# First graph layer: the output weights are applied to h1 ahead of the aggregation, blocks come out finished and are normalized and routed one by one

## The edit

- First layer: `h1 @ Wap[lower half]` (called g0 here) is computed per block of rows, straight as rows, and that is what is split and aggregated. The turning of h1 falls away. One accumulation per block (`message`) adds the image part, `h1 @ Wap[upper half]` and the aggregation, so that a block is finished as soon as its own accumulation ends.
- The image context is computed transposed and multiplied by the lower half of Wap (`img_out`); bim and bap ride in it as one more row.
- The edge counts are cast by ScalarE per block of 1536 x 128 (VectorE before), and the degree sums run per block.
- Normalization, turning and routing go in groups of 2, 2, 2, 2, 2, 1 and 1 blocks, stored per block from ScalarE's queue; the choice of experts runs by groups, the last one over 4 blocks.
- The first normalization comes ahead of the constants and takes its square root on ScalarE; x is loaded ahead of the edges; the zeroing of the counts is GpSimd's first work.
- The experts' weights are loaded at other points: 6 MB at the end of the aggregation, 1.5 MB after the router.
- Expert stage: the second chunk's hidden product comes ahead of a wait. w_self is loaded after the first half of the experts' rows has come back.
- End of the second layer: pairs of blocks, the last two singly with their root on VectorE, the byte operations in groups of 4, 4, 2 and 2.

```diff
-    GROUPS = ((0, 3), (3, 6), (6, 9), (9, 11), (11, 12))
+    GROUPS = ((0, 2), (2, 4), (4, 6), (6, 8), (8, 10), (10, 11), (11, 12))
...
-    L1_GROUPS = ((0, 3), (3, 6), (6, 9), (9, 11), (11, 12))
-    HB = 9
+    ALU_GROUPS = ((0, 4), (4, 8), (8, 10), (10, 12))
+    HB = 8
...
-            sp.dma_start(src_i, src).then_inc(edges_in, 16)
-            sp.dma_start(dst_i, dst).then_inc(edges_in, 16)
             for g in range(XG):
                 sp.dma_start(x_sb[:, g * GB:(g + 1) * GB, :], xb_dram[:, g * GB:(g + 1) * GB, :]).then_inc(x_in[g], 16)
             sp.dma_start(wf_sb, wf.rearrange("(k p) n -> p k n", p=P)).then_inc(attw_in, 16)
+            sp.dma_start(src_i, src).then_inc(edges_in, 16)
+            sp.dma_start(dst_i, dst).then_inc(edges_in, 16)
...
+            sp.wait_ge(cf_used, NB)
+            sp.dma_start(w1v[:, w1_cut:NE - 1], w1d[:, w1_cut:NE - 1]).then_inc(w1_in, 16)
+            sp.dma_start(w2v, w2d).then_inc(w2_in, 16)
             sp.dma_start(b1_row, b1.partition_broadcast(P)).then_inc(ffn_rows_in, 16)
-            sp.wait_ge(xf_out, 16 * len(GROUPS))
+            sp.wait_ge(router_ps, len(GROUPS))
+            for i in range(XR):
+                sp.wait_ge(xf_out[i], 16 * NB // XR)
+            sp.dma_start(w1v[:, 0:w1_cut], w1d[:, 0:w1_cut]).then_inc(w1_in, 16)
...
+            sp.wait_ge(y_top_in[NB // 2 - 1], 16 * TOPK)
             sp.dma_start(ws_sb, w_self.rearrange("(k p) n -> p k n", p=P)).then_inc(l1w_in, 16)
...
-            for k in range(KI):
-                last = mm(ps[0:R, 6, :], img_sb[:, k, :], wim_sb[:, k, :], start=(k == 0), stop=(k == KI - 1))
+            for m in range(DC):
+                for k in range(KI):
+                    last = mm(ps[:, 6, m * R:(m + 1) * R], wim_sb[:, k, m * P:(m + 1) * P], img_sb[:, k, :],
+                              start=(k == 0), stop=(k == KI - 1))
...
+            for k in range(DC):
+                last = mm(ps[0:RA, 6, :], ctx_T[:, k, :], wap_sb[:, k, :], start=(k == 0), stop=(k == DC - 1))
+            last.then_inc(img_out_ps, 1)
...
-            def turn_h1(j):
-                pe.wait_ge(h1_sb, DC * (j + 1))
-                for b in range(j * JB, (j + 1) * JB):
-                    bank = ps[:, 6 + (TR_H1 + b) % 2, :]
-                    turn(TR_H1 + b, [(bank[:, c * P:(c + 1) * P], hT[:, c, b * P:(b + 1) * P]) for c in range(DC)])
...
+            for b in range(NB):
+                pe.wait_ge(h1_sb, DC * (b // JB + 1))
+                if b < 4:
+                    pe.wait_ge(h1_sb, DC * (NJ - 1) + b + 1)
+                else:
+                    pe.wait_ge(lo_ready, b - 3)
+                for k in range(DC):
+                    last = mm(ps[:, 2 + b % 4, :], hT[:, k, b * P:(b + 1) * P], wap_sb[:, k, :], start=(k == 0),
+                              stop=(k == DC - 1))
+                last.then_inc(g0_ps, 1)
...
+            def message(d):
+
+                bank = ps[:, d % 4, :]
+                if d >= 4:
+                    pe.wait_ge(out_read, d - 3)
+                mm(bank, attT[0:RA, d * P:(d + 1) * P], img_out[0:RA, :], start=True, stop=False)
+                for k in range(DC):
+                    mm(bank, hT[:, k, d * P:(d + 1) * P], wap_sb[:, DC + k, :], start=False, stop=False)
+                pe.wait_ge(cf_ready, d + 1)
+                for b in range(NB):
...
+                    mm(bank, cf[d % 2][:, b, :], rows_hi[:, b, :], start=False, stop=False)
+                    last = mm(bank, cf[d % 2][:, b, :], rows_lo[0][:, b, :], start=False, stop=(b == NB - 1))
+                last.then_inc(out_ps, 1)
...
-            pe.wait_ge(agg_sb, DC * NJ)
-            for b in range(NB):
-                if b >= 4:
-                    pe.wait_ge(out_read, b - 3)
-                for k in range(2 * DC):
-                    rows = xT[:, k, b * P:(b + 1) * P] if k < DC else hT[:, k - DC, b * P:(b + 1) * P]
-                    last = mm(ps[:, b % 4, :], rows, wap_sb[:, k, :], start=(k == 0), stop=(k == 2 * DC - 1))
-                last.then_inc(out_ps, 1)
...
+            for d in range(NB):
+                message(d)
+                degree_row(d)
+                if d >= 1:
+                    degree_column(d - 1)
+                if d >= 2 and d % 2 == 0:
+                    turn_group(d - 2, d)
+                if d >= 3 and d % 2 == 1:
+                    route_group(d - 3, d - 1)
+            degree_column(NB - 1)
+            for b in (NB - 2, NB - 1):
+                turn_group(b, b + 1)
+                route_group(b, b + 1)
...
             gate_beta(10, NB)
+            pe.wait_ge(beta_read, 8)
+            hidden(1, 1, None)
+            turn_tokens(2, 2, 0, 1)
+            expert_out(0, 0, None)
             pe.wait_ge(beta_read, NB)
-            expert_step(0, 1, 0)
+            turn_hidden(1, 1, None)
...
+            for g, (g0, g1) in enumerate(GROUPS):
+                for b in range(g0, g1):
...
+                    v.scalar_tensor_tensor(out=x_sb[:, b, :], in0=ps[:, b % 4, :], scalar=0.0, in1=x_sb[:, b, :],
+                                           op0=ALU.max, op1=ALU.add).then_inc(out_read, 1)
+                    dve.wait_ge(out_read, b + 1)
+                row_norms(g0, g1)
+                if 1 <= g <= 4:
+                    choose_group(*GROUPS[g - 1])
+            choose_group(GROUPS[4][0], NB)
...
+            b = NB - 2
+            link(sum_block(b))
+            relu_pair(b - 2)
+            row_scales(b, b + 1)
+            relu_last(b)
+            alu_group(*ALU_GROUPS[1])
+            link(sum_block(b + 1))
+            row_scales(b + 1, b + 2)
+            relu_last(b + 1)
+            alu_group(*ALU_GROUPS[2])
+            alu_group(*ALU_GROUPS[3])
```

More of the change, by code:

```diff
@@ L166, in gnn_moe_kernel @@
         cfb = [work_r[:, a:a + NB * P].rearrange("p (b n) -> p b n", b=NB) for a in (3584, 3584 + NB * P)]
-        deg_row = work[:, 0:512]
+        cf = [work_r[:, a:a + NB * P].rearrange("p (b n) -> p b n", b=NB) for a in (5120, 2048)]
+        deg_row = work[:, 0:3 * P]
         hot = work[:, 1024:1024 + NB * 48].rearrange("p (b c) -> p b c", b=NB)
@@ L283, in gnn_moe_kernel @@
         l1w_in = sem("l1w_in")
-        xf_out = sem("xf_out")
+        xf_out = [sem(f"xf_out{i}") for i in range(XR)]
+        img_out_zero = sem("img_out_zero")
+        img_out_ps = sem("img_out_ps")
+        img_out_ready = sem("img_out_ready")
+        g0_ps = sem("g0_ps")
+        deg_ps = sem("deg_ps")
+        logits_read = sem("logits_read")
         consts_ready = sem("consts_ready")
@@ L506, in gather @@
                     pool.wait_ge(tok_ready, 2)
-                    pool.wait_ge(xf_out, 16 * len(GROUPS))
+                    for i in range(XR):
+                        pool.wait_ge(xf_out[i], 16 * NB // XR)
                 if j >= XS:
@@ L686, in _ @@
             pe.wait_ge(gnnw_in, 96)
+            pe.wait_ge(img_ctx_ready, 2)
+            for k in range(DC):
+                last = mm(ps[0:RA, 6, :], ctx_T[:, k, :], wap_sb[:, k, :], start=(k == 0), stop=(k == DC - 1))
+            last.then_inc(img_out_ps, 1)
             pe.wait_ge(win_bank_free, EG + 4)
[L688 to L696, removed]
@@ L698, in turn_h1 @@
-            def turn_h1(j):
-                pe.wait_ge(h1_sb, DC * (j + 1))
-                for b in range(j * JB, (j + 1) * JB):
-                    bank = ps[:, 6 + (TR_H1 + b) % 2, :]
-                    turn(TR_H1 + b, [(bank[:, c * P:(c + 1) * P], hT[:, c, b * P:(b + 1) * P]) for c in range(DC)])
-            h1_span(0, 0, DC)
-            h1_span(1, 0, DC)
+            for t in range(DC * NJ):
+                j, m = t // DC, t % DC
+                if t >= 4:
+                    pe.wait_ge(h1_sb, t - 3)
+                for k in range(DC):
+                    last = mm(ps[:, 2 + t % 4, :], wn_sb[:, k, m * P:(m + 1) * P], xT[:, k, j * 512:(j + 1) * 512],
+                              start=(k == 0), stop=(k == DC - 1))
+                last.then_inc(h1_ps, 1)
@@ L707, in _ @@
             pe.wait_ge(over_flag, 1)
             mm(ps[:, 1, 0:1], ones_bf[:], over_bf[:], start=True, stop=True).then_inc(over_ps, 1)
[L709 to L713, removed]
             pe.wait_ge(att_ready, 1)
+            pe.wait_ge(img_out_ready, 1)
             for j in range(NJ):
-                bank = ps[0:R, 6 + (TR_ATT + j) % 2, :]
-                turn(TR_ATT + j, [(bank[:, i * P:(i + 1) * P], att[:, j * JB + i, :]) for i in range(JB)])
+                bank = ps[0:RA, 6 + (TR_ATT + j) % 2, :]
+                turn(TR_ATT + j, [(bank[:, i * P:(i + 1) * P], att_all[:, j * JB + i, :]) for i in range(JB)])
@@ L723, in _ @@
             n_over = pe.value_load(over[0:1, 0:1], min_val=0, max_val=P)
[L725 to L736, removed]
@@ L774, in _ @@
-            pe.wait_ge(tr_sb, TR_ATT + NJ)
-            pe.wait_ge(ones_r_ready, 1)
-            aggregate()
+            def message(d):
[3 more added lines that the diff above has]
```

(155 more changed lines are left out.)

358 lines of the change are left out of this document (141 added, 217 removed).

## The computation

```python
# x: 1536 x 512, 49152 edges (src, dst), dst sorted
x = x + L0_gnn(layernorm(x))
x = x + L0_ffn(layernorm(x))          # 8 experts, top 2 of the router's logits
x = x + L1_gnn(layernorm(x))
x = x + L1_alu(layernorm(x))          # byte shifts on one-hot columns, output columns 128 to 159

def L0_gnn(h):
    att = softmax(tanh(h @ Wf + bf + img @ Wi + bi) @ Wa + ba)   # over 36 image rows
    h1 = h @ Wn + bn
    neigh = segment_sum(h1[src], dst)
    msg = neigh + (att @ img) @ Wim + bim
    return relu(concatenate([msg, h1], 1) @ Wap + bap)

def L1_gnn(h):
    agg = segment_sum(h[src], dst) / max(in_degree, 1)
    return relu(layernorm(h @ w_self.T + agg @ w_neigh.T + bias) * gamma + beta)
```

## The kernel as it stood

| | |
|---|---|
| median of three runs | 856.14 us |
| the profiled execution | 854.85 us |
| its span in the trace | 853.0 us |
| TensorE (PE) busy | 714.5 us (84%) |
| VectorE (DVE) busy | 496.3 us (58%) |
| ScalarE (ACT) busy | 275.0 us (32%) |
| GpSimd (POOL) busy | 169.7 us (20%) |
| chain that ended last | PE 62%, DVE 17%, issue 11%, DVEq 7%, ACT 3%, POOL 1% |
| output product L798, PE matmul x192 | 85.4 us busy |
| aggregation L766 and L767, PE matmul x144 each | 57.6 and 56.9 us busy |

### Its profile

How to read it: one execution, slowest core, us unless ns; L and a number is a source line. 1 busy time by engine, 2 the same in 40 slices (tenths; PEclk the granted TensorE clock), 3 DMA queues, 4 the chain that set the end, 5 groups by cost and what they waited for, 6 DMA issues and landing times.

```text
span 853.0 us, 10781 instructions
## 1 busy us (share of the span) xinstructions
PE 714.5 (84%) x3124; PEld 409.4 (48%) x3125; DVE 496.3 (58%) x1295; ACT 275.0 (32%) x359; POOL 169.7 (20%) x153
## 2 busy tenths in 40 slices
PE   0998888887988999999996589999980899999940
PEld 0452333333446777544555356666650445666630
DVE  7317999997822121054245656766772871277787
ACT  2528988881232101102112122222220451232321
POOL 5000000000000000000000337777756500031321
PEclk9989999999999999999996589999995899999985
DMA  9500000000003000300109713324327600001110
GB/s 305 204 1 1 1 1 2 1 1 3 0 1 99 1 2 1 131 18 37 38 37 341 300 35 114 121 101 123 114 71 279 176 0 1 1 1 38 38 38 37
DMA packets 29661, 59.97 MB, mean 70 GB/s; under 512 B 3408, under 2 KB 9424, under 8 KB 29232
## 3 DMA queue, kind: packets, MB, share of 16 engines
q1 hardware_dynamic: 25216, 44.94, 14.5%
q0 software_dynamic: 4400, 14.42, 5.7%
HBM read 44.93 MB, written 14.42 MB: 70 GB/s over the span
## 4 chain that ended last, share of the span: by engine, by line
PE 62%; DVE 17%; issue 11%; DVEq 7%; ACT 3%; POOL 1%; POOLq 0%
PE ps L798 10%; PE ps L871 6%; DVEq L1265 5%; PE ps L694 5%; PE ps L889 5%; PE ps L928 5%; PE ps L766 4%; PE ps L942 4%; PE ps L767 4%; PE ps L602 3%; DVE counts L1269 3%; PE ps L960 3%; PE ps L959 3%; PE ps L570 3%; DVE arena L1259 2%
## 5 line engine op out<-in xcount | busy, mean ns | idle before, releaser
L511 POOL DMA_INDIRECT work<-tokens_dram,tok x24 | 23.7, 989 | 476.8 <-DVE tok L1503 468.4
L1020 ACT ACTIVATE arena<-arena,img_bias 128x1536 f32<-128x1536 f32 x72 | 111.2, 1574 | 17.0 <-PE ps L629 15.3
L798 PE MATMUL ps<-arena 128*128 128x512 f32 x192 | 85.4, 603 | 1.2 <-ACT arena L1063 0.8
L641 PE MATMUL ps<-arena 128*128 128x288 bf16 x384 | 65.0, 290 | 18.0 <-DVE counts L1269 16.7
L570 PE MATMUL ps<-ident,arena 128*128 128x128 f32 x192 | 30.9, 302 | 52.5 <-issue 26.6
L871 PE MATMUL ps<-arena,work 128*128 x248 | 64.5, 405 | 10.1 <-issue 7.0
L641 PEld LDWEIGHTS ps<-arena 128*128 128x128 bf16 x384 | 30.3, 97 | 78.8 <-DVE arena L1259 39.6
L1259 DVE TENSOR_TENSOR arena<-arena,win 128x2304 bf16<-128x2304 int16 x48 | 64.8, 1351 | 0.0
L629 PE MATMUL ps<-arena,work 128*32 128x384 f32 x576 | 61.4, 498 | 0.2 <-DVE loose L1287 0.2
L959 PE MATMUL ps<-rows_hi,work_r 128*128 128x512 f32 x144 | 60.5, 420 | 0.0
L889 PE MATMUL ps<-arena,work 128*128 x124 | 58.6, 595 | 0.6 <-ACT work L1090 0.6
(11 more groups left out here) (240 smaller groups left out, 1141.0 us busy)
## 6 DMA issues: line engine op xcount, KB each, us to landing
expert_rows_dram<-work SPq DMA_DIRECT2D x31, 256.0 KB, 2.0
arena<-in_x_dram SPq DMA_DIRECT2D x6, 1024.0 KB, 9.2
arena<-in_w_dram SPq DMA_DIRECT2D x1, 3072.0 KB, 17.5
tokens_dram<-arena SPq DMA_DIRECT2D x3, 768.0 KB, 3.5
out_dram<-arena SPq DMA_DIRECT2D x3, 768.0 KB, 3.5
arena<-in_wim_dram SPq DMA_DIRECT2D x1, 2048.0 KB, 13.3
arena<-in_wap_dram SPq DMA_DIRECT2D x1, 2048.0 KB, 14.4
arena<-in_w_dram SPq DMA_DIRECT2D x1, 2048.0 KB, 8.4
```

The lines of the kernel that those rows point to most:

```text
L641: last = mm(ps[:, 2 + (q // GC) % 4, 0:WW], oh_lo[pair % 4][:, a, :, c], oh_win[pair % 4][:, a, :, c], start=(q % GC == 0), stop=(q % GC = ...
L798: last = mm(ps[:, b % 4, :], rows, wap_sb[:, k, :], start=(k == 0), stop=(k == 2 * DC - 1))
L1020: nc.scalar.activation(tanh_t[u][:, m, :], node_proj[:, m, :], ACT.Tanh, bias=img_bias[:, m, bass.ds(r, 1)]).then_inc(tanh_sb, 1)
```

## A guess before measuring

TensorE was taken to bound the first graph layer, with vector work after finished blocks where it pauses. Gains of 9 + 6 + 2 + 2 + 3 + 5 = 27 us, a little kept back, gave 830 us, range 817 to 845.

## Measured

Run time went up by 0.79%.

The changed kernel took 858.75 us in the median of 12 runs (855.02 to 862.2). The kernel before, run beside it, took 852.37 us in 12 runs (848.45 to 863.9); the 856.14 us of the front was the median of three. The ratio is 1.0079, with a 95% interval of 1.0049 to 1.0108: the change makes the kernel about 0.8% slower, where 830 us had been forecast. The profiled executions have spans of 857.7 and 853.0 us, 4.7 us apart.

What follows compares the result with a forecast made beforehand.

Steps and rivals of the forecast that it cites:

- 9 us less up to the last output product: First graph layer: h1 turns and their pauses taken away, four image output products added, for a gain of 9 us.
- the turns of h1 and the pauses among them: First graph layer: twelve turns of h1, 7.4 us, and pauses among them, about 5 us, would go.
- the image output: First graph layer: four added products, about 3.5 us at the output product's rate of 0.43 us a record.
- 2 us net at the start: Kernel start: first statistics begin when x lands, gaining about 4 us, of which the longer image context product takes 2.
- 6 us less from the last block to the prefix sums: Last output product to prefix sums: 11 us instead of 17, with one block left to route and four to choose for.
- The little that I kept back: Unsized reserve against the sum: the weight load, now later and larger, may hold the first experts.
- 2 us for the reordered expert start: Expert stage: the reordered start should give 2 us.
- 3 us for w_self: Pause of 24.4 us ahead of the second layer: 3 us less, w_self no longer competing with the rows.
- 5 us less at the end: Kernel end, VectorE busy 46.62 of 56 us: one round of byte operations less and fewer waits give 5 us.
- The forecast's strongest way to the other side: Per-block accumulation waits 2.5 us each for casts, bank reads or normalization, later weights cost 5 us: about 864 us; slower 0.04.

## Looking back

### Why the prediction was wrong

The forecast was a gain of 27 us; the kernel became 0.8% slower. The main cause is in the stage that the change is about. The in-degree of each of the 12 finished blocks is turned from a row to a column by three one-column 32-bit products, and these 36 products cost about 16 us: 8 by their own time, the rest because TensorE's granted clock falls where they stand close to other narrow products. With them left out the kernel took 843.11 us in place of 858.75 (ratio to the kernel before 0.988 in place of 1.008). The second cause is the new end of the second graph layer: with the old end put back alone the kernel took 850.67 us (0.996). With both edits it took 834.02 us (0.978); the forecast, 830 of 856.14 us, is a ratio of 0.969.

Point by point:

- **"9 us less up to the last output product": wrong, and the step that failed.** The last product of the last block ended at 456.5 us, where before the last output product ended at 448.7. From the turning of the attention logits to that point the change cost 15.9 us instead of gaining 9. I had counted what went (12.4 us for the turns of h1 and the pauses among them) and one addition, the four image products, and nothing for the degrees or the clock. Of the aggregation I took over the 288 wide products and not what stands between them. Leaving the 36 products out made the way from the first to the twelfth block 17.4 us shorter in the trace; that is most of the 25 us between 9 gained and 15.9 lost, and the image output and a wait behind h1, below, are some 7 more. The groups of one-column records of the two kernels in this stage say what was missed. Changed kernel, then kernel before:

```profile
L775 PE MATMUL ps<-ident,work 1*128 1x1 f32 x60 | 8.2, 249 | 0.0
```

```profile
L742 PE MATMUL ps<-ident,work 1*128 1x1 f32 x12 | 1.2, 201 | 0.0
```

  The kernel before used 12 transposes, one record each. Now it is a three-way split times twelve blocks times two records of a 32-bit product, 72 records (sixty of them fall in the stretch of this group), each 0.13 us of TensorE's time for one column. "TensorEngine Tiling (Array Packing)" of the Trainium skill says under "Instruction Overhead" that a matmul of one column takes as long as one of 60. The trace agrees that width isn't what is paid: between two groups of wide products, a record of one column took 0.125 us (six in 0.75), one of 8 columns 0.118 (sixteen in 1.88) and one of 128 columns 0.128 (eight in 1.02), each with a weight load of its own. That is several times what 60 cycles at 2.4 GHz would be (0.025 us, an estimate from that page).

- **The clock was not in the sum at all.** It stood at 0.98 in aggregation and output before, where router products stood between output products of about seven us or more. Now degree row, columns and router products follow one another for 3.3 us, and behind that the granted clock falls to the lower of its levels (0.50 in the trace from 347.0 to 352.0 us, 1.2 GHz in place of 2.4). The eight 32-bit records of a block's h1 product, which come next but for the image product, took 5.3 to 6.5 us in place of 3.63, and the stretches of one block in which this happened averaged 0.82 to 0.89. From the first block to the twelfth the stage took 149.7 us. With the columns moved between a block's h1 products and its aggregation, nothing else changed, it took 143.6 us. With none it took 132.3; of the 17.4 us saved 8.2 are the columns' own time and so 9.2 the clock's. "TensorE: Matmul & The Clock Gate" of the Trainium skill says under "What's actually happening" that the lower level is the default and activity releases it. That the fall came behind narrow products and never inside the aggregation fits this, though TensorE showed no pause.

- **The image output was undersized.** I put 3.5 us. The product took 4.94 us, at a granted clock of 0.72 in its stretch, and TensorE waited 2.34 us ahead of it for VectorE's copy of the bias. A further 3.1 us it waited behind h1, since ScalarE cast two blocks of counts (2.84 us) before it copied the turned attention.

- **"2 us net at the start": right in kind, larger in size.** The first statistics began at 6.4 us in place of 12.15, the first turns at 12.22 in place of 18.61. The last logits were turned from 199.55 us on, where before that was 207.65, so 8 us were gained there. The image output took most of it: h1 began at 207.64 in place of 208.99.

- **"6 us less from the last block to the prefix sums": half right, then lost.** This is the way from the last block through the choice of experts to the first product of the dispatch. It took 13.2 us (456.5 to 469.74) in place of 17.1, a gain of 3.9. But the first chunk's product began 38.0 us after the last block, before 38.6. The tokens now arrive 8.8 us after their fetch, before 5.3, because two row loads of 2 MB each run beside it. When these were held back until the tokens had landed, it was 5.6 us again, and the kernel took 863.1 us, for the rows then came late. The little that I kept back for the later and larger weight load was near the right place and too small. That the bytes alone bound the stage was not borne out: 1.5 MB less made the stretch behind the fetch 0.6 us shorter.

- **"2 us for the reordered expert start" and "3 us for w_self": right in size.** The first chunk's product was 7.2 us late, the third's 5.4 us (508.22 and 502.78), so 1.8 us were gained. The pause ahead of the second layer went from 24.42 to 20.30 us, 4.1 us; that the later load of w_self did it, no run shows by itself. At that point the changed kernel was even, 0.8 us ahead (663.13 and 663.89).

- **"5 us less at the end": wrong in sign.** Behind the last product stood 39.6 us in place of 32.7. I had counted one round of byte operations less, and not what the new grouping adds on VectorE, which is busy there for four fifths of the time and sets the pace. The two last blocks, done singly, have their root, their normalization and their beta on VectorE, where ScalarE and GpSimd had helped, and the byte operations for blocks 4 to 7 stand behind that work. VectorE was busy for 32.24 us in 136 instructions in place of 26.07 us in 113. With the old end back it was 26.06 us and the stretch 32.8 us long. Of the 6.2 us some 3 are not the number of instructions but a few slow ones, told at the end; with the old end back one of them is left.

In sum, from the traces: the start and the logits gave 8.1 us, the stretch from there to the last block lost 15.9; dispatch, experts and w_self together gave 8.6, the products of the second layer 1.4, and the end lost 6.9, which leaves the 4.7 us between the spans. The forecast's strongest way to the other side had the blocks wait for ScalarE work, bank reads or normalization, 2.5 us each, and the later weights cost 5 us more, 864 us in all. The waits did not occur: TensorE was busy for 158.43 of 158.43 us. That its 864 us lie near the 858.75 measured is mostly luck.

### What to carry to other kernels

When work is regrouped from few large spans to many small blocks, count every small product that is repeated with the block, in records and not in columns: here 36 turns of one column each cost 16 us, more than half of the 27 that the change was to bring. Look at the granted clock where several kinds of narrow products stand in one stretch; the same ones laid between wide products made the stage 4.5 to 6.2 us shorter in the traces, and the kernel 2.9 us faster in the medians. And where a vector engine sets the pace behind the last product, finer groups pay only if they don't add work to it: the new end had 23 instructions more and was 7 us longer.

### What the runs showed of the hardware that was not expected

In the changed kernel the clock fell in each of the four places with 3.3 us of degree row, columns and router products in one stretch (the 32-bit records behind them took 6.28, 5.33, 5.26 and 6.47 us in place of 3.63), though TensorE had no pause. Three more traces of kernels with the same stage (the old end put back, the row loads held back, a weight load left out) show it in four of four places each, sixteen of sixteen in all. With the columns moved away, so that degree row and router products stood together for 2.6 us, it fell in two of four such places (the blocks' stretches had 0.88, 0.90, and twice 1.00). Without columns it fell in one of eight, over two traces. So the order decided how often the fall came, and did not rule it out.

Behind the last product of the changed kernel, four small VectorE instructions took 1.07 to 1.26 us, where the same ones take 0.16 or 0.17 elsewhere. From its timeline:

```profile
822.80 1.13 DVE L1220 SCALAR_TENSOR_TENSOR rstd<-nt_a,rstd 128x1 f32<-128x1 f32 x1
823.96 1.18 DVE L1218 TENSOR_TENSOR nt_a<-rstd 128x1 f32<-128x1 f32 x1
...
831.96 1.07 DVE L1643 SCALAR_TENSOR_TENSOR work<-work 128x4 f32<-128x4 f32 x1
...
846.47 1.26 DVE L1645 TENSOR_SCALAR work<-work 128x6 f32<-128x6 f32 x1
```

The kernel before has one such there (1.21 us at 845.99), and so have the two kernels with the old end (1.21 us each). The slowness goes with the program and not with the execution: all five traced kernels with the new end have the same four slow instructions, 1.12 to 1.13, 1.18 to 1.19, 1.07 and 1.26 us. These four cost some 4 us of the end, against 1 us; why they are slow, no run here tells.
